# Four products of TensorE cut into narrow column tiles, and two turns of the order moved

**Profiler page.** How to read it: one execution, slowest core, us unless ns; L and a number is a source line. 1 busy time by engine, 2 the same in 40 slices (tenths; PEclk the granted TensorE clock), 3 DMA queues, 4 the chain that set the end, 5 groups by cost and what they waited for, 6 DMA issues and landing times.

```text
span 676.9 us, 21268 instructions
## 1 busy us (share of the span) xinstructions
PE 654.1 (97%) x6978; PEld 440.7 (65%) x6978; DVE 561.6 (83%) x1658; ACT 555.5 (82%) x1153; POOL 532.7 (79%) x882
## 2 busy tenths in 40 slices
PE   7899899999999999999999999999999999999887
PEld 7886465666666666666666666666666666555466
DVE  5538789989998889988999888998899989878642
ACT  1155899999999999999999999999999999877731
POOL 6798787888888888888888898888888889741323
PEclk9899999999999999999999999999999999999999
DMA  4022233232333433423233343343333343322122
GB/s 106 16 55 58 60 77 88 71 92 67 95 88 97 96 78 92 96 72 95 70 88 89 96 97 85 85 97 87 80 73 83 88 97 88 78 77 66 42 74 53
DMA packets 98350, 54.02 MB, mean 80 GB/s; under 512 B 13761, under 2 KB 98241, under 8 KB 98241
## 3 DMA queue, kind: packets, MB, share of 16 engines
q1 hardware_dynamic: 98240, 52.67, 31.8%
HBM read 22.49 MB, written 4.46 MB: 40 GB/s over the span
## 4 chain that ended last, share of the span: by engine, by line
PE 86%; DVE 4%; SPq 3%; issue 2%; POOL 2%; ACT 2%; DMA 2%; POOLq 0%; ACTq 0%; DVEq 0%
PE bank_o L2014 18%; PE bank_s L1975 10%; PE bank_m L1958 10%; PE bank_d L2175 9%; PE bank_d L2153 8%; PE bank_a L2082 4%; PE bank_a L2103 4%; PE bank_a L2072 4%; PE bank_c L2030 3%; PE bank_c L2049 3%; SPq L364 2%; PE bank_d L2138 2%; PE bank_c L2117 2%; PE bank_c L1996 2%; PE bank_s L1905 2%
## 5 line engine op out<-in xcount | busy, mean ns | idle before, releaser
L1375 DVE TENSOR_REDUCE neg_max<-bank_m 128x4 f32<-128x1024 f32 x256 | 311.8, 1218 | 45.9 <-PE bank_m L1958 37.9
L925 ACT ACTIVATE probs<-bank_s 128x1024 f32<-128x1024 f32 x256 | 262.0, 1023 | 21.7 <-PE bank_s L1975 20.6
L2014 PE MATMUL bank_o<-probs,v_one 128*32 128x256 f32 x2048 | 136.8, 385 | 0.0
L749 POOL TENSOR_TENSOR hidw<-hid,mix_wide 128x512 f32<-128x512 f32 x64 | 80.3, 1273 | 31.0 <-DMA mix_wide<-mix_dram 31.0
L1958 PE MATMUL bank_m<-k_stack,q_stack 62*128 62x256 bf16 x1024 | 99.4, 272 | 4.4 <-DVE neg_max L1375 3.6
L1975 PE MATMUL bank_s<-q_stack,k_stack 64*128 64x256 bf16 x1024 | 99.6, 272 | 2.9 <-ACT probs L925 2.7
L2014 PEld LDWEIGHTS bank_o<-probs,v_one 128*32 128x32 f32 x2048 | 53.5, 109 | 45.9 <-issue 19.7
L2175 PE MATMUL bank_d<-w,hidw 128*128 128x128 f32 x512 | 70.3, 281 | 2.1 <-POOL hidw L749 1.5
L2175 PEld LDWEIGHTS bank_d<-w,hidw 128*128 128x128 f32 x512 | 63.8, 191 | 10.5 <-issue 7.2
L2153 PE MATMUL bank_d<-n4T,w_1s 128*32 128x256 f32 (+1 forms) x640 | 66.9, 381 | 0.8 <-ACT hid L1067 0.7
L1958 PEld LDWEIGHTS bank_m<-k_stack,q_stack 62*128 62x128 bf16 x1024 | 38.4, 94 | 37.7 <-issue 12.4
(11 more groups left out here) (130 smaller groups left out, 1355.9 us busy)
## 6 DMA issues: line engine op xcount, KB each, us to landing
mix_wide<-mix_dram SPq DMA_DIRECT2D x64, 256.0 KB, 4.0
q_stack<-parts SPq DMA_DIRECT2D x192, 64.0 KB, 2.3
k_stack<-parts SPq DMA_DIRECT2D x192, 64.0 KB, 2.1
xin<-in_L_attn_x_dram SPq DMA_DIRECT2D x32, 128.0 KB, 2.1
out_dram<-ob SPq DMA_DIRECT2D x32, 128.0 KB, 2.2
q_stack<-max_hi SPq DMA_DIRECT2D x64, 4.0 KB
q_stack<-max_lo SPq DMA_DIRECT2D x64, 4.0 KB
w<-in_L_ffn_W_dram SPq DMA_DIRECT2D x2, 256.0 KB, 3.2
```

What stands on the lines that cost most here:

```text
L749: eng.tensor_tensor(hidw[:, :, ts], hid[:, b.turnof(2), :, ts], mix_wide[:, :, ts], ALU.mult)\
L925: eng.activation(probs[:, 2 * j % P_RING:2 * j % P_RING + 2, :, :].rearrange("p e t n -> p (e t n)"), bank_s[:, :], ACT.Exp).then_inc(p_ok ...
L1375: eng.tensor_reduce(neg_max[:, b.turnof(2), j // 4, :, j % 4, :], bank_m[:, :].rearrange("p (g t n) -> p g t n", g=2, t=TT), AX_X, ALU.max ...
L2014: ins = eng.matmul(bank_o[32 * j:32 * (j + 1), u * N:(u + 1) * N], v_one[:, k, t, PAIRS * rows + PAIR_ORDER[at], :], probs[:, (2 * at + ro ...
```

**Timings so far.**

| what | value |
|---|---|
| median of 3 runs | 679.71 us (678.02 to 680.09) |
| the profiled execution | 678.66 us, span 676.9 us |
| TensorE matmul busy | 654.1 us, 97% of the span |
| TensorE weight load busy | 440.7 us, 65% |
| VectorE, ScalarE, GpSimd busy | 83%, 82%, 79% |
| granted clock of TensorE | 0.997 of full |
| TensorE's share of the chain that ended last | 86% |

**Reference program.**

```python
# first layer, as far as it matters for the change (its scan result is computed in the reference as well)
g   = silu((x @ W_in + b_in) @ W_g + b_g)
out = y * g @ W_out + b_out            # y from a scan over the tokens
x   = x + layernorm(x + out)
# second layer
q, k, v = (xn @ Wq), (xn @ Wk), (xn @ Wv)      # 16 heads of 8
o   = softmax(q k^T / sqrt(8)) v
x1  = x + o @ Wo
gate = xf @ Wg;  cw = softmax of the two largest, else 0
h   = relu(xf @ W1[e]);  y = h @ W2[e]
out = x1 + sum_e cw[e] * y[e]
```

**Patch.** Each wide matmul of four calls becomes four matmuls with 32 of its weight columns each, into four parts of the same bank; the moving operand stays the same, 128 columns. The calls are `attended` (W_o's rows), `inner_out` (the gated unit's second product), `value_rows` (values) and `expert_out` for the first token tile only. In the slot, `gate_rows` moves ahead of `turn_weighed`, and `weigh(at(0), 1)` ahead of `turn_max(at(1), 0)`.

```diff
@@ attended
-                    ins = eng.matmul(bank_c[:, t * D:(t + 1) * D], onT[:, t * P:(t + 1) * P], w_o[:, :],
-                                     start=True, stop=True)
+                    for c in range(0, P, 32):
+                        ins = eng.matmul(bank_c[c:c + 32, t * D:(t + 1) * D], onT[:, t * P + c:t * P + c + 32], w_o[:, :],
+                                         start=True, stop=True)
@@ inner_out
-                        ins = eng.matmul(bank_a[:, t * D:(t + 1) * D], gT[:, f, t * P:(t + 1) * P],
-                                         w_outs[:, f, :], start=(f == 0), stop=(f == FB - 1))
+                        for c in range(0, P, 32):
+                            ins = eng.matmul(bank_a[c:c + 32, t * D:(t + 1) * D], gT[:, f, t * P + c:t * P + c + 32],
+                                             w_outs[:, f, :], start=(f == 0), stop=(f == FB - 1))
@@ value_rows
-                    ins = eng.matmul(bank_c[:, t * D:(t + 1) * D], nT[:, t * P:(t + 1) * P],
-                                     w_qkvs[:, 2, :], start=True, stop=True)
+                    for c in range(0, P, 32):
+                        ins = eng.matmul(bank_c[c:c + 32, t * D:(t + 1) * D], nT[:, t * P + c:t * P + c + 32],
+                                         w_qkvs[:, 2, :], start=True, stop=True)
@@ expert_out
+                wide = P if t else 32
                 for j in range(HB):
-                    ins = eng.matmul(bank_d[:, t * D:(t + 1) * D], hidw[:, j, t * P:(t + 1) * P],
-                                     w_2[:, j, :], start=(j == 0), stop=(j == HB - 1))
+                    for c in range(0, P, wide):
+                        ins = eng.matmul(bank_d[c:c + wide, t * D:(t + 1) * D], hidw[:, j, t * P + c:t * P + c + wide],
+                                         w_2[:, j, :], start=(j == 0), stop=(j == HB - 1))
@@ slot
                 scores_to_weigh(at(0), 1)
                 scores_to_reduce(at(1), 1)
+                gate_rows(at(-2))
                 turn_weighed(at(-1))
-                gate_rows(at(-2))
...
                 scores_to_reduce(at(1), 5)
                 scores_to_weigh(at(0), 5)
+                weigh(at(0), 1)
                 turn_max(at(1), 0)
-                weigh(at(0), 1)
                 turn_third(at(3))
```

**Outcome.** The kernel now needs 0.6% more time.

The changed kernel takes 683.57 us (median of 19 launches, 680.18 to 685.21) against 678.80 us for the kernel before, measured beside it. The ratio is 1.006, with a 95% interval of 1.0047 to 1.0074: slower by about 4.8 us. The profiled launch of the changed kernel took 681.17 us, 2.4 us under its median, so its trace shows a launch on the good side; the profiled launch of before, 678.66 us, stands at its own median.

What follows compares the result with a forecast made beforehand. The prediction took TensorE, 97% busy, to bound the kernel where the change acts. Its terms netted about -0.07 us a slot, -2 us over 28 slots, for a forecast of 678.5 us, no clear change, range 672 to 694 us.

Steps and rivals of the forecast that it cites:

- these two costs in its sum: In each slot, the experts' half entering narrow behind a wide group (1.00 for 0.89) and the values (0.57 for 0.45): +0.23 us.
- That TensorE bounds the slots: Where the change acts, TensorE is 97% busy and its own pace counts; mid-span waits are one unbroken run of its matmuls.
- the narrow form streams no faster: On TensorE, four narrow tiles at once take 107 ns for 128 columns, against 111 ns for wide records already.
- what each entry costs: Changing form on TensorE: wide behind scores costs 0.19 us extra, narrow behind wide 0.14 us, narrow behind narrow nothing.
- The third norm's turn: In each slot this turn, no longer behind sixteen narrow records, takes 0.22 us instead of 0.37: -0.15 us.
- The gate rows ahead of the four turns: In each slot this order gives the turns' data time and lets the heavier load come first: about -0.05 us.
- the slot's sum: The predicted terms of one slot added together: net about -0.07 us, or -2 us over 28 slots.
- The head and tail add nothing clear: Outside the slots, the rewritten products also stand in the head and tail; no clear time was added for this.
- No waits were in the sum: In the slots, other engines were to count only if a turn comes late; the sum had no term for this.
- a floor of 54 ns for a load and its matmul: TensorE's instruction rate: if 54 ns a pair is a floor, 96 narrow pairs a slot take 5.2 us, not 2.7; near 750 us.

**Why the prediction was wrong.**

It said 678.5 us, no clear change with a lean to the faster side, and the kernel became 4.8 us slower (683.57 us, ratio 1.006, 1.0047 to 1.0074). The time lies inside the range of 672 to 694 us; the direction was missed.

**The main cause of the loss.** The four narrow products alone made the kernel 8.7 us slower (687.66 us), the two moved calls alone 3.9 us faster, and together that is the 4.8 us. Two of the four narrow products stand behind wide groups, and there the first narrow tiles cost 0.12 us that the wide form doesn't: the experts' half takes 1.01 us for 0.89 and the values 0.57 for 0.45. With these two put back to wide and all else as changed the kernel took 672.55 us, 11.0 us less than the changed one and 6.5 us less than the kernel before. Of the 11.0 us the rows account for 8.0 (0.25 us in 32 batches); the remaining 3 are of the size of the waits below. The prediction had these two costs in its sum, at +0.23 us a slot; what it missed is below.

**What was right.** That TensorE bounds the slots, that the narrow form streams no faster, and what each entry costs: the prediction had 0.57, 0.86, 1.00 and 0.57 us for the four products, and the trace after has 0.57, 0.87, 1.01 and 0.57. The third norm's turn fell from 0.37 to 0.22 us as it said. The two moved calls alone gave 675.08 against 679.0 us (ratio 0.9951), about what that turn is worth in 28 slots (4.2 us).

**The gate rows ahead of the four turns, -0.05 us a slot.** This step failed. The prediction took 0.05 us off because this would give the turns' data time to come. The pair itself went from 1.13 us with its wait to 1.07, but the second group of scores behind it went from 0.26 to 0.33 us. The move is worth nothing. With it at zero the slot's sum is -0.02 us by the prediction's terms, where it said -0.07; measured is +0.01. In 28 slots that is 2.2 us of the 6.8 us between the -2 us of its sum and the measured +4.8.

**"The head and tail add nothing clear".** This step failed too. The narrow values and experts' half stand in four more batches there, and the turn that pays does not. The changed kernel was 0.5 us late when the slots began and lost another 0.5 us in the tail. It is a term of 1 us that the prediction left out.

**No waits were in the sum.** The prediction said that other engines count only if a turn comes late, and put nothing for it. This step failed too. It cost some 1.5 us in the profiled launch, and the 2.4 us by which a median launch is longer than that one, if they are waits as well, would make it the largest. An undisturbed slot is as long as before (18.78 for 18.77 us), so nearly all that the kernel lost beside head and tail came in single slots, of two kinds.

The first kind is transfers that come late. Narrow products add 4608 instructions and 18 instruction blocks of 16 KB (56 became 74). When a block started in the first 1.7 us of the 8 KB table's transfer to memory, that transfer mostly took 2.9 to 3.7 us, and 1.3 to 1.9 otherwise; 13 of 32 were slow, and 7 before. When a second block then fell on an issue of the same queue, that issue took 1.3 to 1.8 us for 0.6. Both together made the queue some 2 us late or more, and the rows with the maxima came after TensorE wanted them. With the four narrow products and the old order (687.66 us, ratio 1.0135) this happened in four places and cost 4.0 us; in the profiled launch of the changed kernel in two, for 0.75 us. More blocks alone don't do it: with 5086 instructions on reached semaphores added to the kernel before, which made 76 blocks, only 1 of 32 such transfers was slow. The link from the blocks to the late rows is read from the traces; no run changed the blocks alone. With the store issued behind these rows the waits were gone from the trace and the median was 681.09 us, while the same swap left the kernel before at 678.94 us. The intervals with and without the swap overlap (1.0025 to 1.0058, and 1.0047 to 1.0074), so that the swap's 2.4 us is likely and not proved.

The second kind is one turn for which the change used up VectorE's lead. Before, TensorE turned the experts' weights (the mix) 0.45 us after VectorE had them ready, and in every seventh slot, where VectorE is later, 0.11 to 0.17 us after it. The moved turn and the narrow products ahead of it bring TensorE there 0.26 us earlier, so that it waits in these four slots, 0.15 to 0.22 us each, 0.7 us in all. The kernel with the values and the experts' half put back to wide has the same four waits.

The Trainium skill, "Runtime: NRT & Kernel Launch", section "Instruction fetch mechanics", says that instructions are refilled in blocks of 16 KiB or 256 instructions and that crossing a boundary is "mostly hidden". The trace agrees on the size (4608 instructions brought 18 blocks, 1.21 MB in 74 packets). Beside such blocks, though, a small transfer of another queue landed 1.7 us later, so here the cost was not hidden from everyone.

**The strongest danger it named, a floor of 54 ns for a load and its matmul, does not exist.** 32 narrow pairs took 0.87 us, 27 ns a pair. So the 750 us it gave for that case was far off.

**What stays open.** Why VectorE is later in every seventh slot was not looked into. The profiled launch of the changed kernel took 2.4 us less than its median, and no trace shows where a median launch loses these; more slots hit by late rows would fit, as in the kernel with the old order, and are not shown.

**What to carry to other kernels.**

Cut a matmul into narrow column tiles only where the group ahead of it is narrow already or is one behind which a wide group pays for its first weights; behind a wide group the wide form is free and the narrow one pays 0.12 us each time. Add up such a change place by place, and try its parts alone: here one part of it was worth -6.5 us and the other +11. When TensorE has no slack, list for each of its turns how long before it the data is ready, in the worst slot and not in the usual one: a turn that comes 0.26 us earlier met data that was only 0.11 to 0.17 us ahead. Count what a change adds in instructions as well, and look for a small round trip through memory whose lateness everything behind it in the queue inherits.

**What the runs showed of the hardware.**

- TensorE took 64 instructions (32 weight loads and 32 matmuls, in four column tiles) in 0.87 us, 13.6 ns each. The Trainium skill, "TensorE: Matmul & The Clock Gate", section "Back-to-back issue gap", has an issue floor of about 25 ns for a matmul of 1 to 64 columns. The matmuls here stream 128 columns each, in four tiles at once, and come 27 ns apart, which is just above that floor.
- Waits on a semaphore that has long been reached are not free in TensorE's queue: 5086 instructions that only wait added 255 us, 50 ns each, nearly four times what a narrow matmul or its load takes.
- An 8 KB transfer landed after 3.5 us with an instruction block beside it and after 1.8 us without; in 61 of the 63 that took over 2.9 us a block had started in the first 1.7 us, and in 12 of the 129 others.
- In six traces all 112 DMA issues of over 1.2 us (usual: 0.6) had an instruction block in flight; of the 3735 shorter ones 407 had.
